# Routing the first feed-forward of a four-layer transformer to two experts per token

**Profiler page.** How to read it: one execution, slowest core, us unless ns; L and a number is a source line. 1 busy time by engine, 2 the same in 40 slices (tenths; PEclk the granted TensorE clock), 3 DMA queues, 4 the chain that set the end, 5 groups by cost and what they waited for, 6 DMA issues and landing times.

```text
span 1260.8 us, 31260 instructions
## 1 busy us (share of the span) xinstructions
PE 1022.8 (81%) x9670; PEld 755.2 (60%) x9670; DVE 792.6 (63%) x2798; ACT 649.9 (52%) x1910; POOL 579.1 (46%) x822
## 2 busy tenths in 40 slices
...
DMA packets 37070, 45.55 MB, mean 36 GB/s; under 512 B 4976, under 2 KB 31344, under 8 KB 35952
## 3 DMA queue, kind: packets, MB, share of 16 engines
...
q0 software_dynamic: 2048, 4.20, 1.1%
...
## 4 chain that ended last, share of the span: by engine, by line
PE 44%; issue 18%; DVE 14%; POOL 12%; ACT 7%; DMA 2%; SPq 1%; ACTq 1%; POOLq 1%; DVEq 0%
POOL shared L1892 4%; PE bank L987 4%; POOL early L1886 3%; PE bank L213 3%; PE bank L1228 3%; PE bank L1579 3%; PE bank L1238 3%; DVE shared L548 2%; PE bank L272 2%; PE bank L967 2%; PE bank L968 2%; PE bank L969 2%; PE bank L230 2%; PE bank L282 1%; PE bank L251 1%
## 5 line engine op out<-in xcount | busy, mean ns | idle before, releaser
L396 ACT ACTIVATE shared<-bank 128x512 f32<-128x512 f32 x192 | 104.2, 595 | 50.4 <-PE bank L260 47.2
L667 POOL CAST ks<-pcol 128x16 bf16 (+1 forms) x32 | 8.6, 269 | 245.0 <-DVE qkv L533 186.5
L1708 ACT ACTIVATE shared<-bank,m 128x128 f32<-128x128 f32 x256 | 90.8, 380 | 48.7 <-DVE m L1781 48.6
L1892 POOL TENSOR_TENSOR shared<-shared,rec 128x512 f32<-128x512 f32 x64 | 78.8, 1247 | 72.3 <-DVE rec L1786 72.3
L554 DVE TENSOR_REDUCE m<-bank 128x4 f32<-128x512 f32 x128 | 82.1, 683 | 39.1 <-PE bank L230 38.9
L1886 POOL TENSOR_TENSOR early<-early 128x1024 f32<-128x1024 f32 x32 | 60.7, 1898 | 77.1 <-ACT early L1685 77.0
L659 POOL TENSOR_TENSOR ks<-qkv,one 128x384 bf16<-128x384 f32 x96 | 69.7, 726 | 49.2 <-PE bank L204 32.9
L1039 ACT ACTIVATE grouped<-bank 128x512 f32<-128x512 f32 x64 | 37.8, 598 | 90.6 <-PE bank L969 90.6
L548 DVE CUSTOM_DVE_ANT_0 shared<-bank,amf 128x128 bf16<-128x128 f32 x256 | 56.7, 286 | 29.7 <-issue 29.7
L659 POOL TENSOR_TENSOR qs<-qkv,one 128x384 bf16<-128x384 f32 x96 | 69.2, 721 | 3.8
L1481 POOL TENSOR_TENSOR shared<-early,one 128x512 f32<-128x512 f32 x46 | 47.8, 1041 | 46.4 <-PE bank L1228 46.3
...
## 6 DMA issues: line engine op xcount, KB each, us to landing
...
```

What stands on the lines that cost most here:

```text
L396: nc.scalar.activation(K.pt[:, u % 2, :], K.pC[u % 2][:, :], ACT.Exp).then_inc(K.exp_done, 1)
L1708: op = nc.scalar.activation(K.pt[:, u % 2, a * T:(a + 1) * T], K.pS[u % 2][:, a * T:(a + 1) * T], ACT.Exp, bias=K.m[:, h:h + 1], accum_out ...
L1892: nc.gpsimd.tensor_tensor(p, p, K.rec[:, 4 * u:4 * u + 4].unsqueeze(2).to_broadcast([T, 4, T]), ALU.mult).then_inc(K.p3_ready.sem, 1)
```

**Old kernel.**

- median of 3 runs: 1258.03 us (1255.99 to 1258.18)
- the profiled execution: 1262.61 us, span 1260.8 us
- TensorE matmul busy: 1022.8 us (81%)
- VectorE busy: 792.6 us (63%)
- ScalarE busy: 649.9 us (52%)
- GpSimd busy: 579.1 us (46%)
- DMA: 45.55 MB, mean 36 GB/s
- chain that ended last: PE 44%, issue 18%, DVE 14%, POOL 12%, ACT 7%

**Computes.**

```python
h = layernorm(x, ln2_scale, ln2_shift)
scores = h @ gate_w                                   # 2048 tokens x 8 experts
topk_scores, topk_idx = jax.lax.top_k(scores, 2)
topk_probs = softmax(topk_scores)
weight = sum(one_hot(topk_idx, 8) * topk_probs[..., None], axis=1)
hid = silu(einsum('td,edh->eth', h, w1)) * einsum('td,edh->eth', h, w2)   # 256 hidden
out_e = einsum('eth,ehd->etd', hid, w3)
x = x + einsum('etd,te->td', out_e, weight)
```

**Modification.** Layer 0's feed-forward takes the routed path. Two experts are chosen for each token, and each block of rows is scattered twice, so that there are 32 scatters and 39 tiles. A tile's w1 and w2 lie side by side and are copied together by GpSimd; the four matmuls of 128 columns give both halves, ScalarE takes the silu of one, VectorE multiplies the other to it, and two matmuls go down. The products are plain float32, without the split into parts. The rows come back by two gathers per block, four blocks after the tiles and the others one per step of attention 1, where VectorE adds them to x with the two weights. The loops of attention 1 on VectorE and GpSimd are unrolled. The weights of layer 1 are loaded after the tiles instead of before the feed-forward. GpSimd no longer splits weights in the last four steps of attention 0.

```diff
+TILES0 = 2 * B + E - 1
+TILES_OF = (TILES0, TILES, TILES)
...
-def pipeline(eng, body, before, after):
+def pipeline(eng, body, before, after, unrolled=False):
+    if unrolled:
+        for c in range(-before, B + after):
+            body(Step(0, c))
+        return
...
+FETCH1 = {c: (c + 8,) for c in range(-4, 8)}
...
+def fetch_pair(nc, pool, K, b):
+    lanes = len(K.y_in)
+    pool.wait_ge(K.y_taken, 2 * (b - lanes + 1)) if b >= lanes else None
+    for to, slot in ((K.y_back, K.slot), (K.y_back2, K.slot2)):
+        nc.gpsimd.indirect_dma_start(to[:, b, :], None, K.rows_in,
+                                     bass.IndirectOffsetOnAxis(ap=slot[:, b:b + 1].bitcast(U32), axis=0)).then_inc(K.y_in[b % lanes], 16)
+
+def collect_pair(nc, dve, K, b):
+    dve.wait_ge(K.y_in[b % len(K.y_in)], 32 * (b // len(K.y_in) + 1))
+    for n, (y, w) in enumerate(((K.y_back, K.top_p), (K.y_back2, K.top_q))):
+        nc.vector.scalar_tensor_tensor(batch(K.x, b), y[:, b, :], w[:, b:b + 1], batch(K.x, b),
+                                       ALU.mult, ALU.add).then_inc(K.y_taken, 1)
+        dve.wait_ge(K.y_taken, 2 * b + n + 1)
...
 # attn_dve, body
+        if lay == 1 and st.exists():
+            collect_pair(nc, dve, K, st.n)
...
-        if lay and s.static() and s.c == B - 1:
+        if s.static() and s.c == B - 1:
             route_choose(nc, dve, K, lay, 0)
...
-    pipeline(dve, body, 4, 1)
+    pipeline(dve, body, 4, 1, lay == 1)
...
 # attn_pool, body
-        if lay and s.static() and s.c == B:
+        if s.static() and s.c == B:
             route_scatter(nc, pool, K, lay, 0)
+        if lay == 1:
+            for b in FETCH1.get(s.c, ()):
+                fetch_pair(nc, pool, K, b)
...
-        if lay == 0 and s.static() and B - 4 <= s.c < B:
-            split_weights(nc, pool, K, 0, 2 * (s.c - (B - 4)), 2)
-    pipeline(pool, body, 4, 1)
+    pipeline(pool, body, 4, 1, lay == 1)
...
-def ffn_pe(nc, pe, K, kind):
-def ffn_act(nc, act, K, kind):
-def ffn_dve(nc, dve, K, kind):
...
 # routed_pe
-        for hb in range(4):
+        for hb in range(F.blocks):
             mm = nc.tensor.matmul(K.pY[j % 2][:, 0:D], K.th[:, j % 2, hb, :], one_of(F.w3, e, hb),
...
 # routed_act
+    def silu(j):
+        wait(act, F.t_h, j + 1)
+        wait(act, F.t_hd, j - 1)
+        nc.scalar.activation(K.tsilu[:, j % 2, :], K.pH[j % 2][:, 0:2 * T], ACT.Silu).then_inc(F.t_ha.sem, 1)
...
+def route_choose2(nc, dve, K, part):
+    ...
+    for best, top in ((rh1, K.rm), (rh2, K.rm2)):
+        c.link(nc.vector.reduce_max(top[:, p], rl, AX.X))
+        c.link(nc.vector.tensor_tensor(best, rl, wide(top), ALU.is_equal))
+        c.link(nc.vector.tensor_tensor(best, best, desc, ALU.mult))
+        c.link(nc.vector.reduce_max(K.ri[:, p], best, AX.X))
+        ...
...
 # routed_dve
+    def gated(j):
+        wait(dve, F.t_ha, j + 1)
+        wait(dve, F.t_y, j - 1)
+        nc.vector.tensor_tensor(K.th[:, j % 2, 0:2, :].rearrange("p h n -> p (h n)"), K.tsilu[:, j % 2, :],
+                                K.pH[2 + j % 2][:, 0:2 * T], ALU.mult).then_inc(F.t_hd.sem, 1)
...
 # route_scatter
     for b in range(PARTS[part].start, PARTS[part].stop):
-        nc.gpsimd.indirect_dma_start(K.rows_in, bass.IndirectOffsetOnAxis(ap=K.slot[:, b:b + 1].bitcast(U32), axis=0),
-                                     K.rx[:, b, :], None).then_inc(K.r_scattered, 16)
+        for slot in (K.slot, K.slot2)[:2 if kind == 0 else 1]:
+            nc.gpsimd.indirect_dma_start(K.rows_in, bass.IndirectOffsetOnAxis(ap=slot[:, b:b + 1].bitcast(U32), axis=0),
+                                         K.ffn[kind].rx[:, b, :], None).then_inc(K.r_scattered, 16)
...
 # routed_pool, after the tiles
     for b in range(4):
-        fetch_y(nc, K, b)
+        if kind == 0:
+            fetch_pair(nc, pool, K, b)
+        else:
+            fetch_y(nc, K, b)
...
 # ScalarE's program
             attn_act(nc, act, K, 0)
-            act.wait_ge(K.w_split, 8)
+            routed_act(nc, act, K, 0)
+            wait(act, F0.t_y_done, TILES0)
             act.wait_ge(K.zeroed, 16 * 5)
             load_layer(1)
-            ffn_act(nc, act, K, 0)
             attn_act(nc, act, K, 1)
```

More of the change, by code:

```diff
@@ L62 @@
 FFN_COUNTS = {n: [NGR] * 4 for n in ("var_ready", "rstd_step", "rstd_ready", "stat_step", "xn_ready", "xT_ready", "xT_done")}
[L63 to L67, removed]
+FFN_COUNTS.update({n: [TILES0, TILES, TILES, NGR] for n in ("xh_ready", "xl_ready", "y_ready", "acc_done")})
+FFN_COUNTS.update({"l_ready": [NGR] * 3 + [0], "d_ready": [2, 2, 2, 0], "e_ready": [1, 1, 1, 0], "w_ready": [3, 2, 2, 0]})
+FFN_COUNTS.update({n: [TILES0, TILES, TILES, NGR * 3] for n in ("a_ready", "b_ready", "silu_done", "h_done")})
+FFN_COUNTS.update({"gate_step": [28, 14, 14, 0]})
 class Names:
@@ L341, in body @@
             probs_v(s, 3)
-        if lay and s.static() and s.c == B - 2:
+        if s.static() and s.c == B - 2:
             wait(pe, K.qt_done, k0 + B)
             route_transpose(nc, pe, K, lay, 0)
-        if lay and s.static() and s.c == B - 1:
+        if s.static() and s.c == B - 1:
             route_logits(nc, pe, K, lay, 1)
@@ L435, in body @@
             keep_kT(nx)
-        if lay and s.static() and s.c == B - 4:
+        if s.static() and s.c == B - 4:
             route_rstd(nc, act, K, lay, 0)
             route_rstd(nc, act, K, lay, 1)
-        if lay and s.static() and s.c == B - 3:
+        if s.static() and s.c == B - 3:
             route_rstd(nc, act, K, lay, 2)
-        if lay and s.static() and s.c == B - 1:
+        if s.static() and s.c == B - 1:
             route_keep(nc, act, K, lay, 2)
@@ L480, in collect_y @@
 def collect_y(nc, dve, K, r, g):
-    dve.wait_ge(K.y_in[g], 16 * (BACK[g + 1] - BACK[g]) * (r + 1))
+    dve.wait_ge(K.y_in[g], 32 * len(range(g, B, len(K.y_in))) + 16 * (BACK[g + 1] - BACK[g]) * (r + 1))
     for b in range(BACK[g], BACK[g + 1]):
@@ L486, in collect_y @@
     op.then_inc(K.y_taken, 1)
-    dve.wait_ge(K.y_taken, (len(BACK) - 1) * r + g + 1)
+    dve.wait_ge(K.y_taken, 2 * B + (len(BACK) - 1) * r + g + 1)
 def attn_dve(nc, dve, K, lay):
@@ L586, in residual @@
         nc.vector.tensor_tensor(K.yb[:, :], K.pM[:, 0:D], bias, ALU.add).then_inc(K.y_done, 1)
+        if lay == 0 and s.static() and s.c == B - 1:
+            dve.wait_ge(K.y_done, k + 1)
+            c = Chain(dve, K.res_step, s.n, 1)
+            c.link(nc.vector.tensor_tensor(batch(K.x1, s.n), batch(K.x1, s.n), K.yb[:, :], ALU.add))
+            nc.vector.tensor_tensor(batch(K.x, s.n), batch(K.x, s.n), batch(K.x1, s.n), ALU.add).then_inc(K.x_done, 1)
         if lay == 1 or (lay == 2 and s.static() and s.c == B - 1):
@@ L705, in body @@
             split_q(n3)
-        if (lay == 0 or (lay == 2 and not (s.static() and s.c == B))) and pr.exists():
+        if lay != 1 and not (s.static() and s.c == B) and pr.exists():
             residual(pr)
-        if lay and s.static() and s.c == B:
+        if s.static() and s.c == B:
             route_scatter(nc, pool, K, lay, 0)
+        if lay == 1:
+            for b in FETCH1.get(s.c, ()):
+                fetch_pair(nc, pool, K, b)
         if lay == 2 and s.static():
@@ L1010, in ffn_act @@
-def ffn_act(nc, act, K, kind):
[L1011 to L1051, removed]
-            act.preload_act_table_set(LN_EXP)
-            rstd(g + 1)
-            keep_xT(g + 1)
-    groups(act, body)
-    act.preload_act_table_set(LN_EXP)
@@ L1191, in route_logits @@
     F = K.ffn[kind]
+    for sem, count in F.gate_loaded:
+        pe.wait_ge(sem, count)
     wait(pe, F.xT_done, g + 1)
@@ L1214, in routed_pe @@
 def routed_pe(nc, pe, K, kind):
-    F, r = K.ffn[kind], kind - 1
+    F, n_tiles = K.ffn[kind], TILES_OF[kind]
     def turn(j):
-        pe.wait_ge(K.xt_in[j % 8], 16 * (uses_of(j, 8) * r + j // 8 + 1))
+        pe.wait_ge(K.xt_in[j % 8], 16 * (uses_until(kind, j, 8) + j // 8 + 1))
         wait(pe, F.t_xT_done, j - 1)
-        nc.tensor.transpose(K.pR[j % 2][:, 0:T], K.rx[:, j % B, :], K.ident[:, :]).then_inc(F.t_xT.sem, 1)
+        nc.tensor.transpose(K.pR[j % 2][:, 0:T], F.rx[:, j % B, :], K.ident[:, :]).then_inc(F.t_xT.sem, 1)
     def up(j):
@@ L1247, in routed_pe @@
         pe.wait_ge(sem, count)
-    pe.wait_ge(K.r_table, r + 1)
+    pe.wait_ge(K.r_table, kind + 1)
     turn(0)
@@ L1251, in routed_pe, with uses_until @@
     up(0)
-    for j in range(TILES):
-        if j + 2 < TILES:
+    for j in range(n_tiles):
+        if j + 2 < n_tiles:
             turn(j + 2)
-        if j + 1 < TILES:
+        if j + 1 < n_tiles:
             up(j + 1)
         down(j)
-def uses_of(j, count):
-    return (TILES - j % count + count - 1) // count
+def uses_until(kind, j, count):
+    return sum((n - j % count + count - 1) // count for n in TILES_OF[:kind])
 def hidden_bank(K, j, hb):
@@ L1281, in route_rstd, with affine @@
     nc.scalar.activation(K.rrs[:, cut], K.rln[:, cut], ACT.Exp, scale=-0.5).then_inc(F.rstd_ready.sem, 1)
```

(198 more changed lines are left out.)

143 lines of the change are left out of this document (21 added, 122 removed).

**Effect.**

| | before | after |
|---|---|---|
| median | 1257.01 us (1253.43 to 1258.18, 4 runs) | 1237.66 us (1235.43 to 1239.59, 4 runs) |
| span of the profiled execution | 1260.8 us | 1237.8 us |
| TensorE matmul busy | 1022.8 us | 930.6 us |
| GpSimd busy | 579.1 us | 664.3 us |

What follows compares the result with a forecast made beforehand. SyncE's load and store issues, not TensorE, were taken to pace the new stage's tiles. 145 us for 183 gains 38 us, perhaps 3 more, less 11 in attention 1: about 30 us less, 1228 us, range 1208 to 1248 us.

Steps and rivals of the forecast that it cites:

- Scatters: New first feed-forward, before the first load: 16 more scatters on GpSimd, 0.97 + 0.30 us each, add 20 us.
- Tiles: New first feed-forward: SyncE's issues, one every 1.12 us, pace the tiles; 16 more tiles, 32 more issues, add 36 us.
- The sum for the stage: New first feed-forward: 87 us of layer 1's stage plus 20, 36 and about 2 us makes 145 us.
- The step that failed: First feed-forward, from about 250 to 433.55 us: some 183 us replaced by 145, a gain of 38 us, perhaps 3 more.
- a longer choice and the second gather together: New first feed-forward: choosing two experts and gathering a second time add about 2 us.
- the 3 us for the splitting of weights: End of attention 0: GpSimd no longer splits weights there, perhaps 3 us more gain.
- Attention 1: Attention 1: 24 gathers on GpSimd, 30 us in all, and 32 more VectorE additions; 11 us charged as loss.
- The way to a slower kernel: TensorE at half clock, tiles 2.8 us for 2.2 (+23 us), gathers lengthen attention 1 (+19 us): 1270 us; slower: 0.05.

**Why the prediction was right, and what it missed.**

- **The main cause: a stage paced by TensorE became a stage paced by the issue of DMAs.** Before, the first feed-forward, with TensorE busy for 156 of the 170 us from 260 to 430 us, held attention 1's first statistics until 433.55 us; after, they stand at 402.87 us, 30.7 us sooner, and 7.2 us of that are lost in attention 1. The new stage takes 144.1 us from its first scatter: 43.1 us until the first tile is loaded, 87.1 us of tiles, 14.0 us of return. TensorE's 92 us less of work show only in part, since it no longer sets the pace.
- **Scatters, forecast +20 us for 16 more: right.** They follow each other on GpSimd, one in 1.27 us, and from 280 to 300 us no other engine works. With the second scatter of each block left out, the stretch to the first load fell from 43.1 to 22.7 us and the kernel took 1217.6 us for 1237.7.
- **Tiles, forecast at SyncE's pace, 2.2 us each: right.** A load and a store are issued every 2.21 us, and each reads its row from a table first. With the row kept in a register from load to store, a tile took 1.57 us, and the kernel 1217.3 us. So a read cost about 0.64 us there. The Trainium skill, "DMA: Bandwidth & Descriptors", section "Latency and other measured facts", gives about 600 ns as the floor of a `tensor_load`; if the read counts as one, the 0.64 us agree.
- **The sum for the stage, forecast 145 us: right, 144.1 us.** The price was taken from the routed stage of layer 1 in the same trace, which has the same limits.
- **The step that failed: that the stage replaces 183 us from 250 us on, and starts some 3 us sooner.** The first scatter came at 258.74 us, 12 us later than that. The price began at the first scatter, and so left out what stands ahead of it; only 2 us had been charged for a longer choice and the second gather together. The trace shows two things there. The work for the routing now lies within the end of attention 0, and that attention fell behind: VectorE's outputs of its last four sequences came 1.1 us sooner, then 2.3, 5.1 and 9.8 us later than before. So nothing shows of the 3 us for the splitting of weights. And from TensorE's last logits for the first twelve blocks, at 250.10 us, to the first scatter, 8.6 us pass with the choice of two experts, the ranks and the slots. By these numbers, as an estimate, some 5 of the 12 us are the lag and the rest is the choice. The first statistics of attention 1 had been forecast at 250 - 3 + 145 = 392 us and came at 402.87. No run took this term apart: the trace shows when things came, and that the routing's work made attention 0 fall behind is a reading of it.
- **Attention 1, forecast 11 us slower: right in kind, 7.2 us in size, and the cause was GpSimd's gathers.** The 24 gathers stand in GpSimd's order ahead of the splits of q and k that TensorE waits for; its wait for q grew from 3.4 to 10.2 us, while VectorE waited for no gathered row there. With 12 gathers left out and every addition on VectorE kept, attention 1 took 145.3 us, as much as before the change (145.0), and the kernel 1232.8 us. The cost isn't proportional to GpSimd's time: half of the gathers fit in its idle time.
- **A possible gain that is not there.** The 4 MB of layer 1's weights, now loaded right behind the last tile, delay the first gathered rows: VectorE waited 15.8 us for them. Loaded later, attention 1 began 9.9 us after the last tile instead of 16.9, and the kernel took 1241.3 us (1233.4 to 1241.9), no less than with the early load. Of these 7.0 us 3.7 went back within attention 1, where GpSimd is the tightest engine. The rest was covered by 3.0 us in the stretch from layer 2's first scatter to the end, which took 430.9 us for 427.9; it took 430.3 us in the kernel before too, so this need not be the move's doing, and what sets it stays open.
- **The way to a slower kernel** did not come: from 310 to 380 us, in the tiles, the granted clock was 1.00, the level of 2.4 GHz, also where TensorE was busy for 7.48 us in 10.
- **Of the 10.6 us that were missing** (30 forecast, 19.4 measured by medians), the late first scatter made 11.7 us too much and attention 1 gave 3.8 us back, so that two errors partly cancelled. The stage's own sum was 0.9 us under its forecast. Between the profiled spans the gain was 23.0 us; the last 3.6 us are the spread between executions, since the profiled one stood 5.6 us above the median before (1262.61 us) and 1.9 us above it after (1239.59 us).
